# Cross-attention on one core: side units on every second step, and layer normalisation two batches ahead

## The chip, the cores and the metric

The kernel runs on one core of a Trainium2 chip. The engines named below are PE (TensorE, matrix products; PEld is its loading of the stationary operand), DVE (VectorE), ACT (ScalarE), POOL (GpSimd) and SP (SyncE, which here only issues DMA). The metric is device time in microseconds (us) of one execution.

## What is computed

Eight batches. Each has a text of 256 rows and an audio context of 1601 rows, both 256 wide, with 16 heads of 16 columns. All is in 4-byte floats.

```
a = layer_norm(ctx) * gamma + beta                 # per row of the 1601 x 256 context
Q = x @ Wq.T;  K = a @ Wk.T;  V = a @ Wv.T         # 16 heads of 16 columns
scores = Q K^T / 4, masked;  attn = softmax(scores)
out = x + tanh(gate) * (concat(attn V) @ Wo.T)
```

## The kernel before

**Steps.** The context is cut into 13 chunks of 128 rows (the last has 65), the heads into 4 quads. A batch is 4 x 13 = 52 *steps*, one quad and one chunk each. In a step PE makes the scores of the quad transposed (context rows on the partitions), in two halves A and B of 512 columns (`score`, L561, four matmuls), into two PSUM banks. ACT takes the exponential of each half into `probs` (L749). One step later PE multiplies them with V (`mix`, L601: four products of 17 columns side by side, the 17th column giving the softmax's sum) and accumulates over a quad's 13 steps in one bank, `mixed`.

**Finds.** The softmax needs each row's maximum first. 18 steps ahead of a quad's first step PE makes the same scores with the text on the partitions (`find`, L581: 32 pieces of some 400 columns per quad, so two or three a step, in three banks), and DVE reduces each piece to its maximum (`search`, L774). The maximum goes, cut in three bf16 parts, as extra rows into the score product (unit M).

**Side units.** All else that PE does hangs as a *unit* on a step, by the table `UNITS` (L84): QT and QP (transpose and project the text), XT 0 to 6 (transpose the normalised context), K 0 to 7 (two halves of four pieces, six matmuls each), V 0 to 6 (two chunks each, twelve matmuls), M 0 to 3, O 0 to 3 (transpose `mixed` at a quad's end), A and F (output projection). Units use two PSUM banks (`sides`) in turn, and each is *taken* by ACT or DVE in the program order of that engine: ACT after the step's two exponentials, DVE after the step's searches. A K unit is copied by ACT into `k_parts` (L713); DVE then subtracts that copy from the bank (L819) for the low part. XT is copied twice by ACT, as it is (`audio_t`) and rounded (`audio_hi`, L691); POOL subtracts (`audio_lo`, L313).

**Order.** PE goes through a step as `PE_ORDER = "fAfBfsm"`: find, score A, find, score B, third find, side units, then `mix` of the step before. 32 of the 52 steps carry a unit. Batch b's steps carry the whole preparation of batch b+1. A stretch b = -1 of 52 steps without scores prepares batch 0; there units may use four banks.

**Normalisation.** In batch b's steps 0 to 6 DVE takes the statistics of batch b+1 (two chunks a step, L853), and from step 11 it normalises 10 of the 13 chunks in place, POOL the other three (L330).

**DMA.** SP issues all, in the order of `body` (L410): context and text of b+1, K of quad 3, result, residual, Q, K of quads 0 to 2. K goes from `k_parts` to `k_rows` in 12 pieces of 16 partitions per quad (`load_k`, L389), once the half is taken. `k_parts` holds both halves; `v_rows` holds one batch, so V of the next is written behind the last quad's `mix` (L721).

Of the kernel before, what the change touches and what calls it, by code (L numbers as in the profile page):

```python
# [35 lines left out]
P = 128  # L36
# [6 lines left out]
TC = T // P  # L43
# [40 lines left out]
UNITS = sorted(  # L84
    [(0, "V", 6, 0), (1, "O", QUADS - 1, -1), (3, "A", 0, -1), (5, "F", 0, -1)]
    + [(SC * (q + 1) + 1, "O", q, 0) for q in range(QUADS - 1)]
    + [(SC * q + 10, "M", (q + 1) % QUADS, (q + 1) // QUADS) for q in range(QUADS)]
    + [(4, "QT", 0, 1), (8, "QP", 0, 1)]
    + [(s, "XT", n, 1) for n, s in enumerate((13, 15, 16, 17, 19, 20, 22))]
    + [(s, "K", n, 1) for n, s in enumerate((18, 21, 25, 25, 29, 30, 31, 33))]  # L90
    + [(s, "V", n, 1) for n, s in enumerate((42, 45, 46, 48, 49, 51))],
    key=lambda u: u[0],
)

FIRST_UNITS = [at for at, u in enumerate(UNITS) if u[3] == 1]
# [3 lines left out]
NORMS = {"DVE": [c for c in range(SC) if c % 4 < 3], "Pool": [c for c in range(SC) if c % 4 == 3]}  # L99
STATS_AT = {n: [2 * n + i for i in range(2) if 2 * n + i < SC] for n in range((SC + 1) // 2)}  # L100
EPS_STEP = len(STATS_AT)
AUDIO_SPLIT_STEP = 16
REFINE_STEP = EPS_STEP + 2

# [4 lines left out]
PE_ORDER = "fAfBfsm"  # L111
# [10 lines left out]

def last_first_unit(slot, before=len(UNITS)):

    return [at for at in FIRST_UNITS if first_slot(at) == slot and at < before][-1:]
# [12 lines left out]
def xattn_kernel(nc, x, ctx, mask, wq, wk, wv, wo, gamma, beta, gate, out):  # L138
    with ExitStack() as stack:
# [23 lines left out]
        v_rows = sb("v_rows", [P, SC, HEADS, HD + 1])  # L163
# [5 lines left out]
        k_parts = sb("k_parts", [P, KHALF, PARTS, S_EVEN], F32R)  # L169
# [15 lines left out]
        mask_f = k_parts[0:B, 0].rearrange("p a s -> p (a s)")[:, 0:SPAD].bitcast(F32)  # L185
        bias = k_parts[0:B, 1].rearrange("p a s -> p (a s)")[:, 0:SPAD]
        mask_t = sb("mask_t", [P, SC, B])
        mask_c = sb("mask_c", [P, SC])
# [42 lines left out]
        normed = {"Pool": sem("normed_pool"), "DVE": sem("normed_dve")}  # L231
        mask_col = sem("mask_col")
# [41 lines left out]
        def side_units(b, k):  # L274

            return [(u[1], u[2], b + u[3], at) for at, u in enumerate(UNITS)
                    if u[0] == k and 0 <= b + u[3] < B]
# [26 lines left out]
        def split_audio(engine, index):  # L304
# [50 lines left out]
        def _(sp):  # L355
# [54 lines left out]
            def body(b):  # L410
                if exists(b + 1) and b >= 0:
                    load_audio(sp, b + 1)
                    load_text(sp, b + 1)
# [626 lines left out]
```

## Time and profile before

| | |
|---|---|
| median of 3 runs | 949.36 us (937.25, 949.36, 950.92) |
| the profiled execution | 947.19 us, of which its span on the core is 945.4 |
| busy, share of the span | PE 896.3 us (95%), DVE 699.2 (74%), ACT 654.6 (69%), POOL 158.1 (17%) |
| chain that ended last | PE 76%, DVE 15%, ACT 5%, waiting for nothing shown 3% |
| DMA | 72.54 MB, mean 77 GB/s |

A timeline row reads: start, duration, engine, line, operation, tiles written and read, shape, how many; in brackets the idle time just before and who ended it. Matmuls overlap, so what one costs is read from start to start, not from its duration. A matmul row often stands for half a product: the products with `mixed` show eight matmuls a step for four in the program.

### The profile page before, as it was taken

What the parts mean: (1) busy time and instruction counts of PE and PEld (TensorE: products, weight loads), DVE (VectorE), ACT (ScalarE), POOL (GpSimd) and SP (SyncE); (2) the same over time, 40 slices, a digit from 0 to 9 for tenths busy, and PEclk for the clock granted to TensorE, in tenths of its full rate; (3) what the DMA queues carried; (4) which work ended last, traced back from release to release, by engine and by line L of the source; (5) the groups of instructions that cost most, each with busy time, mean ns of one, the idle gap of its engine ahead of it and who ended that gap; (6) DMA issues with size and microseconds to landing.
All of it is one profiled execution on the core that took longest, in us unless ns stands there. A gap on an engine that the chain in (4) does not pass through costs nothing.

```text
span 945.4 us, 20312 instructions
## 1 busy us (share of the span) xinstructions
PE 896.3 (95%) x7773; PEld 561.0 (59%) x7773; DVE 699.2 (74%) x1709; ACT 654.6 (69%) x1225; POOL 158.1 (17%) x169
## 2 busy tenths in 40 slices
PE   4599999999999999999999999999999999999997
PEld 3465566655656556665666556665566656666554
DVE  7467977688776986779776887867877797767840
ACT  4405787768777695767877696775967778676774
POOL 6500320024001230013100240022300132000000
PEclk9758999999999999999999999997999999999999
DMA  4594307542475406733175424753167430734000
GB/s 150 87 155 98 57 10 108 127 77 57 57 109 117 93 3 93 149 55 78 14 108 122 88 47 63 101 123 71 20 84 151 62 79 6 111 47 76 2 2 12
DMA packets 45409, 72.54 MB, mean 77 GB/s; under 512 B 8808, under 2 KB 39032, under 8 KB 45312
## 3 DMA queue, kind: packets, MB, share of 16 engines
q1 hardware_dynamic: 44624, 71.24, 42.4%
q8 instruction: 62, 1.02, 0.4%
q14 instruction: 35, 0.29, 0.1%
q10 hardware_dynamic: 688, 0.00, 0.0%
HBM read 25.52 MB, written 6.34 MB: 34 GB/s over the span
## 4 chain that ended last, share of the span: by engine, by line
PE 76%; DVE 15%; ACT 5%; issue 3%; DMA 1%; POOL 0%; SPq 0%; ACTq 0%; DVEq 0%; POOLq 0%
PE found L596 20%; PE mixed L613 19%; PE sides L320 16%; PE scores L575 12%; DVE piece_max L779 9%; DVE audio L330 3%; ACT probs L749 2%; PE sides L557 2%; PE sides L509 2%; PE scores L320 2%; PE sides L530 1%; DVE bn L853 1%; ACT q_rows L733 1%; DMA audio<-in_ctx 1%; PE sides L544 1%
## 5 line engine op out<-in xcount | busy, mean ns | idle before, releaser
L779 DVE TENSOR_REDUCE piece_max<-found 128x1 f32<-128x400 f32 (+2 forms) x1024 | 547.1, 566 | 136.2 <-PE found L596 128.3
L749 ACT ACTIVATE probs<-scores 128x512 f32<-128x512 f32 x832 | 454.2, 598 | 141.7 <-PE scores L575 141.0
L596 PE MATMUL found<-k_rows,q_rows 52*128 52x400 f32 (+1 forms) x1024 | 366.3, 403 | 19.1 <-DVE piece_max L779 10.1
L575 PE MATMUL scores<-q_rows,k_rows 52*128 52x256 f32 x1664 | 337.2, 318 | 6.0 <-ACT probs L749 5.3
L596 PEld LDWEIGHTS found<-k_rows,q_rows 52*128 52x128 f32 x1024 | 191.4, 189 | 207.3 <-DVE piece_max L779 127.8
L613 PE MATMUL mixed<-probs,v_rows 128*17 128x256 f32 x3328 | 267.4, 389 | 0.4 <-ACT probs L749 0.4
L575 PEld LDWEIGHTS scores<-q_rows,k_rows 52*128 52x128 f32 x1664 | 221.6, 187 | 32.6 <-ACT probs L749 22.7
L613 PEld LDWEIGHTS mixed<-probs,v_rows 128*17 128x17 f32 x3328 | 59.3, 95 | 70.1 <-issue 34.4
L724 ACT ACTIVATE v_rows<-sides,mask_c 128x256 f32<-128x256 f32 (+1 forms) x96 | 40.8, 472 | 66.0 <-PE sides L320 48.3
L979 POOL COPY v_rows<-mask_c 128x32 f32<-128x32 f32 (+1 forms) x56 | 14.0, 259 | 425.1 <-PE mixed L613 425.0
L819 DVE TENSOR_TENSOR k_parts<-sides,k_parts 128x400 fp32r<-128x400 f32 (+2 forms) x60 | 34.5, 575 | 50.4 <-ACT k_parts L713 50.4
L313 POOL TENSOR_TENSOR audio_lo<-audio_t,audio_hi 128x512 fp32r<-128x512 f32 (+1 forms) x49 | 53.0, 1081 | 107.6 <-ACT audio_hi L691 107.6
L320 PE MATMUL sides<-w_hi,audio_hi 128*128 128x256 f32 (+1 forms) x192 | 59.3, 309 | 0.0
L320 PE MATMUL sides<-w_hi,audio_lo 128*128 128x256 f32 (+1 forms) x192 | 54.3, 283 | 0.0
L320 PE MATMUL sides<-w_lo,audio_hi 128*128 128x256 f32 (+1 forms) x192 | 54.2, 282 | 0.0
L713 ACT ACTIVATE k_parts<-sides 128x400 fp32r<-128x400 f32 (+2 forms) x60 | 31.2, 520 | 29.2 <-PE sides L320 29.2
L320 PE MATMUL sides<-audio_hi,w_hi 128*128 128x400 f32 (+1 forms) x120 | 47.5, 396 | 0.0
L853 DVE BATCH_NORM_STATS2 bn<-audio 128x6 f32<-128x256 f32 (+1 forms) x104 | 42.6, 415 | 3.2 <-DMA audio<-in_ctx 3.1
L691 ACT ACTIVATE audio_t<-sides,beta_c,gamma_c 128x512 f32<-128x512 f32 (+1 forms) x59 | 41.3, 701 | 1.7 <-DVE audio_lo L313 1.4
L320 PE MATMUL sides<-audio_lo,w_hi 128*128 128x400 f32 (+1 forms) x120 | 42.4, 353 | 0.0
L320 PE MATMUL sides<-audio_hi,w_lo 128*128 128x400 f32 (+1 forms) x120 | 42.1, 351 | 0.0
L995 POOL TENSOR_TENSOR rstd<-var_eps,minus_half 128x13 f32<-128x13 f32 x8 | 19.6, 2454 | 133.9 <-DVE var_eps L862 133.9
(100 smaller groups left out, 739.8 us busy)
## 6 DMA issues: line engine op xcount, KB each, us to landing
k_rows<-k_parts SPq DMA_DIRECT2D x384, 100.1 KB
audio<-in_ctx SPq DMA_DIRECT2D x24, 512.0 KB, 5.5
q_rows<-q_scratch SPq DMA_DIRECT2D x48, 128.0 KB, 4.3
q_scratch<-q_parts SPq DMA_DIRECT2D x8, 512.0 KB, 3.0
text<-in_x SPq DMA_DIRECT2D x8, 256.0 KB, 6.7
residual<-in_x SPq DMA_DIRECT2D x8, 256.0 KB, 2.9
out_dram<-result SPq DMA_DIRECT2D x8, 256.0 KB, 2.2
k_rows<-bias_scratch SPq DMA_DIRECT2D x64, 13.0 KB
```

Source lines behind the costliest of these rows:

```text
L313: engine.tensor_tensor(audio_lo[where], whole, audio_hi[where].bitcast(F32), ALU.subtract).then_inc(audio_low, 1)
L320: mm = nc.tensor.matmul(out, stationary(a, i), moving(b, i), start=(at == 0), stop=(at == len(products) - 1))
L575: mm = nc.tensor.matmul(scores[:, at % SCORE_BANKS, T * j:T * (j + 1)], k_rows[first:first + ALL_ROWS, 2 * q + j, P * c:P * (c + 1)], q_ro ...
L596: nc.tensor.matmul(found[:, at % FOUND_BANKS, 0:hi - lo], q_rows[first:first + ALL_ROWS, b % 2, pair, P * c:P * (c + 1)], k_rows[first:fir ...
L613: mm = nc.tensor.matmul(mixed[32 * j:32 * j + HD + 1, 0:T], v_rows[:, c, QUAD * q + j, :], probs[:, k % PROBS, T * at:T * (at + 1)], start ...
L691: last = nc.scalar.activation(tile, side[:, frm:frm + width], ACT.Identity, bias=beta_c[:, i:i + 1], scale=gamma_c[:, i:i + 1])
L713: nc.scalar.activation(k_parts[:, half, 0, lo:hi], side[:, 0:hi - lo], ACT.Copy)\
L724: last = nc.scalar.activation(v_rows[0:rows, c, :, 0:HD], side[0:rows, D * (c % 2):D * (c % 2 + 1)].rearrange("p (h d) -> p h d", d=HD), A ...
L749: nc.scalar.activation(probs[:, k % PROBS, 2 * T * half:2 * T * (half + 1)], scores[:, at % SCORE_BANKS, :], ACT.Exp)\
L779: nc.vector.tensor_reduce(piece_max[:, q % 2, TC * j + c, piece:piece + 1], found[:, at % FOUND_BANKS, 0:width], AX.X, ALU.max).then_inc(f ...
L819: nc.vector.tensor_tensor(k_parts[:, half, 1, lo:hi], side[:, 0:hi - lo], k_parts[:, half, 0, lo:hi].bitcast(F32), ALU.subtract)\
L853: nc.vector.bn_stats(bn[0:rows, c, :], audio[0:rows, c, :]).then_inc(stats, 1)
```

## The change

- `UNITS` is now made from a table `SIDES`: units stand on odd steps alone (1 to 49, 25 of them). V is 13 units of one chunk, QP two of one half, F two of one text tile; M 1 and M 2 stand behind QP 1 and F 1.
- A step's order on PE is find, score A, find, score B, third find, `mix`, side units: `mix` stands ahead of the units.
- Statistics of batch b+2 are taken in batch b's steps 20 to 33, one chunk a step. POOL normalises all 13 chunks (DVE for batch 0 alone, in one go).
- For batches 1 to 7 ACT copies XT once; POOL makes `audio_hi` from `audio_t`, then `audio_lo`.
- `v_rows` has two buffers, its mask column is written in one POOL instruction a batch, and ACT scales V by `mask_t` directly.
- `k_parts` holds one half: ACT waits with a half's first piece for the loads of the other half.
- SP loads context and text two batches ahead, and places them ahead of Q and K.

```diff
+SIDES = {
+    1: "O3- XT0 XT1", 3: "A0- QT0", 5: "XT2 XT3", 7: "XT4 XT5", 9: "XT6 QP0", 11: "QP1 M1",
+    13: "K0", 15: "O0 K1", 17: "K2", 19: "K3", 21: "F0-", 23: "F1- M2",
+    25: "V0 V1", 27: "O1 V2", 29: "V3 V4", 31: "V5", 33: "V6 V7", 35: "M3 V8",
+    37: "K4", 39: "K5", 41: "O2 K6", 43: "K7", 45: "V9 V10", 47: "V11", 49: "M0 V12",
+}
...
-PE_ORDER = "fAfBfsm"
+PE_ORDER = "fAfBf"
...
-        v_rows = sb("v_rows", [P, SC, HEADS, HD + 1])
+        v_rows = sb("v_rows", [P, 2, SC, HEADS, HD + 1])
...
-        k_parts = sb("k_parts", [P, KHALF, PARTS, S_EVEN], F32R)
+        k_parts = sb("k_parts", [P, PARTS, S_EVEN], F32R)
...
             def body(b):
-                if exists(b + 1) and b >= 0:
-                    load_audio(sp, b + 1)
-                    load_text(sp, b + 1)
                 if exists(b):
                     load_k(b, QUADS - 1)
+                if exists(b + 2):
+                    load_text(sp, b + 2)
+                    load_audio(sp, b + 2)
+                if exists(b + 1):
+                    load_q(b + 1)
+                    load_k(b + 1, 0)
...
-                        if what == "s":
-                            for kind, index, n, at in side_units(b, k):
-                                free_side(b, at)
-                                unit(kind, index, n, at)
...
-                        if what == "m" and k > 0 and exists(b):
-                            mix(b, k - 1)
-                        if what == "m" and k == 0 and exists(b - 1):
-                            mix(b - 1, STEPS - 1)
+                    for step in MIXES.get(k, ()):
+                        of = b - (k == 0)
+                        if exists(of):
+                            mix(of, step)
+                    for kind, index, n, at in side_units(b, k):
+                        free_side(b, at)
+                        unit(kind, index, n, at)
...
-                        for q in (2 * half, 2 * half + 1):
-                            if n > 0:
-                                act.wait_ge(quad_in[q], DMA * QUAD_DMAS * n)
...
+                        for q in (2 * (1 - half), 2 * (1 - half) + 1):
+                            wait(act, quad_in[q], DMA * QUAD_DMAS * (n + half))
...
             def body(b):
                 for k in range(STEPS):
...
-                    pieces = normalisation(b, k)
+                    pieces = normalisation(b + 2, k)
...
+                if exists(b + 2):
+                    power(b + 2)
+                    pool.wait_ge(rstd_ready, b + 3)
+                    for c in range(SC):
+                        normalise(nc.gpsimd, c)
```

The first place is PE around a K unit in a batch (`sides` written from `audio` parts and weights; `mixed` is the product with V). Before, around K 6:

```order
L596 MATMUL found<-k_rows,q_rows 128x400
L320 MATMUL sides<-audio_hi,w_hi 128x400
L320 MATMUL sides<-audio_lo,w_hi 128x400
L320 MATMUL sides<-audio_hi,w_lo 128x400
L320 MATMUL sides<-audio_hi,w_hi 128x400
L320 MATMUL sides<-audio_lo,w_hi 128x400
L320 MATMUL sides<-audio_hi,w_lo 128x400
L613 MATMUL mixed<-probs,v_rows 17x256 x4
```

And now, around K 2:

```order
L626 MATMUL mixed<-probs,v_rows 17x256 x4
L338 MATMUL sides<-audio_hi,w_hi 128x400
L338 MATMUL sides<-audio_lo,w_hi 128x400
L338 MATMUL sides<-audio_hi,w_lo 128x400
L338 MATMUL sides<-audio_hi,w_hi 128x400
L338 MATMUL sides<-audio_lo,w_hi 128x400
L338 MATMUL sides<-audio_hi,w_lo 128x400
L608 MATMUL found<-k_rows,q_rows 128x400
```

The products with V have gone from behind the unit to ahead of it; the next step's find follows the unit at once.

The second place is DVE over steps 13 to 18 now (`piece_max` is a search, `k_parts` the subtraction of a K unit, `mixed_sb` the copy of a quad's sums that frees `mixed`):

```order
L788 TENSOR_REDUCE piece_max<-found 128x1 x5
L828 TENSOR_TENSOR k_parts<-sides,k_parts 128x402
L949 COPY mixed_sb<-mixed 128x256
L788 TENSOR_REDUCE piece_max<-found 128x1 x5
L840 RECIPROCAL inv_sum<-sides 128x8
L843 TENSOR_TENSOR attn<-sides,inv_sum 128x2x64
L828 TENSOR_TENSOR k_parts<-sides,k_parts 128x400
L788 TENSOR_REDUCE piece_max<-found 128x1 x5
```

Before, a quad's copy stood without a K subtraction in front:

```order
L779 TENSOR_REDUCE piece_max<-found 128x1 x11
L937 COPY mixed_sb<-mixed 128x256
L779 TENSOR_REDUCE piece_max<-found 128x1 x3
L830 RECIPROCAL inv_sum<-sides 128x8
L833 TENSOR_TENSOR attn<-sides,inv_sum 128x2x64
```

So the copy that the next step's `mix` needs is now queued behind the K subtraction at step 13, and likewise at step 39.

The third place is SP at the start. Before, Q of batch 0 followed the setup:

```order
L369 DMA bias_scratch<-k_parts 8x1664
L375 DMA q_scratch<-q_parts 128x4x256
L385 DMA q_rows<-q_scratch 16x8x256 x6
L399 DMA k_rows<-k_parts 16x1601 x12
```

Now:

```order
L387 DMA bias_scratch<-v_rows 8x1664
L369 DMA text<-in_x 128x2x256
L358 DMA audio<-in_ctx 128x4x256 x3
L364 DMA audio<-in_ctx 65x256
L393 DMA q_scratch<-q_parts 128x4x256
L403 DMA q_rows<-q_scratch 16x8x256 x6
L417 DMA k_rows<-k_parts 16x1601 x12
```

Text and context of batch 1 have moved ahead of Q and K of batch 0.

## Rows read from the trace of the kernel before

**Rows 1.** Who waited for whom: us in total, times, longest us.

```profile
PEld found L596 <- DVE piece_max L779: 127.8, 306, 0.9
...
PE found L596 <- DVE piece_max L779: 10.1, 31, 0.5
```

**Rows 2.** Chain that ended last: the QP units of batches 3 to 5 (start, us).

```profile
429.38 1.94 PE sides L530 x8
...
538.66 1.94 PE sides L530 x8
...
652.51 1.94 PE sides L530 x8
```

**Rows 3.** Timeline of PE, batch 3, steps 28 to 34 (K units at 29, 30, 31, 33).

```profile
471.51 0.45 PE L596 MATMUL found<-k_rows,q_rows 52*128 52x400 f32 x1
...
473.60 0.34 PE L596 MATMUL found<-k_rows,q_rows 52*128 52x400 f32 x1
...
475.17 0.63 PE L613 MATMUL mixed<-probs,v_rows 128*17 128x256 f32 x8
475.73 0.44 PE L596 MATMUL found<-k_rows,q_rows 52*128 52x400 f32 x1
...
478.20 0.45 PE L596 MATMUL found<-k_rows,q_rows 52*128 52x402 f32 x1
...
480.84 0.45 PE L596 MATMUL found<-k_rows,q_rows 52*128 52x400 f32 x1
...
482.57 0.50 PE L575 MATMUL scores<-q_rows,k_rows 52*128 52x256 f32 x2
...
484.85 0.45 PE L596 MATMUL found<-k_rows,q_rows 52*128 52x402 f32 x1
...
485.38 0.34 PE L596 MATMUL found<-k_rows,q_rows 52*128 52x400 f32 x1
485.65 0.63 PE L613 MATMUL mixed<-probs,v_rows 128*17 128x256 f32 x8
```

**Rows 4.** Timeline of PE, batch 3, steps 45 to 48 (V at 45, 46, 48).

```profile
503.88 0.34 PE L596 MATMUL found<-k_rows,q_rows 52*128 52x400 f32 x1
...
505.76 0.63 PE L613 MATMUL mixed<-probs,v_rows 128*17 128x256 f32 x8
...
509.09 0.45 PE L596 MATMUL found<-k_rows,q_rows 52*128 52x402 f32 x1
...
513.43 0.45 PE L596 MATMUL found<-k_rows,q_rows 52*128 52x400 f32 x1
```

**Rows 5.** Timeline of ACT, batch 3, step 32: its two exponentials.

```profile
481.44 1.09 ACT L749 ACTIVATE probs<-scores 128x512 f32<-128x512 f32 x2 [0.54 <-PE scores L575]
```

**Rows 6.** Timeline of DVE, batch 3, behind unit K 7.

```profile
484.94 0.57 DVE L819 TENSOR_TENSOR k_parts<-sides,k_parts 128x399 fp32r<-128x399 f32 x1 [1.18 <-ACT k_parts L713]
485.43 0.57 DVE L779 TENSOR_REDUCE piece_max<-found 128x1 f32<-128x402 f32 x1
```

**Rows 7.** Timeline of ACT, batch 3: one copy of an XT unit.

```profile
439.89 0.78 ACT L691 ACTIVATE audio_t<-sides,beta_c,gamma_c 128x512 f32<-128x512 f32 x1
```

**Rows 8.** Groups by line and shape: count | busy us, mean ns | idle before.

```profile
L313 POOL TENSOR_TENSOR audio_lo<-audio_t,audio_hi 128x512 fp32r<-128x512 f32 x42 | 49.9, 1188 | 86.9 <-ACT audio_hi L691 86.9
...
L330 POOL TENSOR_SCALAR audio<-audio,mean_var,rstd 128x256 f32<-128x256 f32 x21 | 25.7, 1231 | 24.5 <-DVE rstd L886 24.5
```

**Rows 9.** Timeline of DVE at the start: the first searches.

```profile
49.05 11.17 DVE L779 TENSOR_REDUCE piece_max<-found 128x1 f32<-128x402 f32 x23 [8.29 <-PE found L596]
```

**Rows 10.** Timeline of PE at the start: first finds, first scores.

```profile
48.34 1.00 PE L596 MATMUL found<-k_rows,q_rows 52*128 52x402 f32 x3 [8.73 <-issue]
...
81.56 0.50 PE L575 MATMUL scores<-q_rows,k_rows 52*128 52x256 f32 x2
```

**Rows 11.** Page: granted TensorE clock in 40 slices of 23.6 us, in tenths.

```profile
PEclk9758999999999999999999999997999999999999
```

**Rows 12.** Groups by shape, DVE, 330 to 351 us: searches beside busy POOL.

```profile
L779 DVE TENSOR_REDUCE piece_max<-found 128x1 f32<-128x400 f32 x12 | 6.5, 566 | 0.1
```

## What I expected before the run

> **What bounds the kernel now.** The page says that PE is busy for 95% of the span, so the first view is who PE waits for. Its loads waited 127.8 us for DVE's searches (306 times, 0.9 at most), but its matmuls only 10.1 us [rows 1]: most of the first number lies under the matmuls of the step before. The second view is the chain that ended last; the same unit, QP, stands on it in each batch, and its starts give the period of a batch: 538.66 - 429.38 = 109.28 us, and 652.51 - 538.66 = 113.85 for the next [rows 2]. Third, the timeline of PE within a batch, since a share of busy time hides what a step is made of. Steps come in pairs of five finds (two and three). Two steps that both stand behind a side step take 478.20 - 475.73 = 2.47 and 480.84 - 478.20 = 2.64 with a K unit each [rows 3]. What a K unit costs is read inside one step: third find to `mix` is 475.17 - 473.60 = 1.57, and the same stretch without a unit is 485.65 - 485.38 = 0.27 [rows 3]; so K costs 1.30. V by the same reading costs 505.76 - 503.88 - 0.27 = 1.61 [rows 4].
>
> Less the units, the two steps behind side steps cost 1.17 + 1.34 = 2.51. Pairs in which the second step does not follow a side step cost more: 475.73 - 471.51 - 1.30 = 2.92, and 513.43 - 509.09 - 1.61 = 2.73 [rows 3, 4]. The reason is the loop through ACT: half B of a step may not be written until the exponential of the last B has been read. The two exponentials that start at 481.44 end at 481.44 + 1.09 = 482.53 [rows 5], and the scores of B start at 482.57 [rows 3]. A side unit hides this wait; a step without one ahead of it pays (2.92 + 2.73) / 2 - 2.51 = 0.32. So the bound is PE with its units in side steps, and PE, ACT and two banks in turn elsewhere.
>
> **The change, part by part.** Terms are per batch first; seven batches carry side units beside scores.
>
> *Fewer side steps.* 32 become 25. Seven more steps do not follow a side step: 7 x 0.32 = **+2.2**. Against it, each group of units has an entry cost. V is twelve matmuls of 256 columns (3072), K six of 400 (2400); 1.61 - 1.30 = 0.31 for 672 columns makes 2400 worth 1.11, and leaves 0.19 of K's 1.30. Seven entries fewer: 7 x 0.19 = **-1.3**. The matmuls themselves are the same number.
>
> *Statistics and normalisation.* DVE did both in steps 0 to 20, where its queue of searches runs late. Now 13 statistics lie singly in steps 20 to 33, POOL normalises, and ACT copies XT once instead of twice: seven copies of 0.78 fewer [rows 7], on an engine that the loop above needs. What the removed stalls are worth is bounded by 10.1 / 7 = 1.4 (matmul waits) and 127.8 / 7 = 18.3 (load waits) [rows 1]. I take twice the lower, **-2.9**: most load waits are covered, and only 20 of 52 steps are relieved.
>
> *The K turn.* Before, `mix` stood between a K unit and the next find. Behind K 7 the next find starts at 484.85 [rows 3], `mix` takes 475.73 - 475.17 = 0.56 [rows 3], so K ended at E = 484.29. ACT copies, DVE, which waited for that copy, subtracts at 484.94, and its first search behind it starts at 485.43 [rows 6], E + 1.14, and frees its bank one pitch later: 23 searches took 11.17, 0.486 each [rows 9], so E + 1.62. In the new order the next step starts at E. K units stand on steps of two finds, the step behind has three; with three banks the first of these three is wanted again by the step after, which without a wait would start 1.34 behind E (the three-find step above). So it waits 1.62 - 1.34 = 0.28, and 6 of 8 K units pay this. At steps 13 and 39 a quad has ended: DVE's copy of `mixed` stands behind the K subtraction, and the next step's `mix` waits for it. It is no longer than a search (256 columns against 400), so it ends by E + 1.14 + 0.49 = 1.63, while `mix` would start near E + 1.34 - 0.56 = 0.78: 0.85 each. What is behind the waiting `mix` is all of PE's program. 6 x 0.28 + 2 x 0.85 = **+3.4**; it can be 0 if ACT and DVE reach the unit sooner than in that row.
>
> Sum per batch 2.2 - 1.3 - 2.9 + 3.4 = +1.4, times seven **+9.8**.
>
> *The start.* K 0 of batch 0 now stands behind all seven XT units rather than four. Three units with two ACT copies of 0.78 each [rows 7] (POOL's subtraction, 1.19 [rows 8], lies beside them) put off K 3 and with it the first finds by 4.7: from 48.34, ahead of which PE stood idle for 8.73 while K was loaded [rows 10], to 53.04. Then the new wait: `k_parts` holds one half, so ACT may write K 4 only when quads 0 and 1 are in `k_rows`. Quad 1 is loaded behind quad 0; it comes between 0 and one such idle time, 8.73, later, and I take the whole, as its DMAs queue behind quad 0's: 61.8. Of the 44 finds of this stretch some ten are through by then, 34 remain: copy and subtraction 1.1 (E + 1.14 above), 34 x 0.486 = 16.5, four subtractions of 0.57, and a step of 1.5 to the first scores: 83.2 against 81.56 [rows 10], **+1.6** (from -3, if batch 1's normalisation in one go frees DVE early, to +5, the whole shift).
>
> *The clock.* The period from 538.66 to 652.51 is 4.6 us longer than the one before it [rows 2], and the page shows a granted clock of 0.7 in the 28th slice (637 to 661 us) beside 0.9 around it [rows 11]: a stretch at the lower level, 1.2 GHz. It followed steps 2 to 4 of a batch, in which PE starved behind DVE's statistics. Those statistics are moved away, so I take it as gone: **-4.5** (a choice; 0 if it comes anywhere else).
>
> *At nothing.* POOL's 13 normalisations take 13 x 1.23 = 16 us [rows 8], and lie two batches ahead. POOL's rounding of XT has no row; between the normalise of 256 columns (1.23) and twice that it adds 9 to 17 us to seven subtractions of 1.19 [rows 8], 17 to 26 us from step 1 on, and the first parts are wanted by K 0 at step 13, some 26 us in. That just holds; without that cover K 0 is late by what is missing. Context two batches ahead and Q behind it are transfers with over ten steps to spare. V's second buffer and the mask column drop waits that the page puts off PE's path.
>
> POOL beside DVE could cost too: but twelve searches beside a busy POOL took 566 ns [rows 12], and one with POOL idle 0.57 us [rows 6], so I put nothing. The Trainium skill, "GPSIMD Engine Reference", section 1 (Specifications), says that POOL shares its SBUF interfaces with DVE and contends with DVE instructions of two SBUF inputs or in a two-port mode; a search reads PSUM and has one input, so by that rule the trace agrees, and only normalising beside other DVE work could tell.
>
> **The sum.** 947.19 (the profiled execution: span 945.4 and 1.8 around it) + 1.6 + 9.8 - 4.5 = **954.1 us**, against a median shown of 949.36: no change that a measurement could tell, as about 2% (930.4 to 968.3) is what this kernel's runs can separate.
>
> **The rivals.**
> *Faster.* The K turn doesn't bind, because DVE, relieved of statistics, reaches the subtraction earlier, and the start doesn't move: 7 x (1.4 - 3.4) = -14.0, 947.19 - 14.0 - 4.5 = 928.7. For it: 74% busy DVE has room. Against: the subtraction waited for ACT, not for a late DVE [rows 6].
> *Slower.* `mix` now stands directly ahead of a unit: 17 columns side by side in the array, then the full 128. In the trace a unit always followed a find. If that turn costs an entry more, 0.2 (near the 0.19 above), on 25 steps of seven batches: 35 us, 954.1 + 35 = 989. It decides from (968.3 - 954.1) / 175 = 0.08 us a step. For it: the units' entry of 0.19 shows that a turn costs something. Against: each step has as many turns as before, in another order. The Trainium skill, "TensorEngine Tiling (Array Packing)", Tiling Modes, Key Properties, says that changing the tiling mode drains TensorE; by that rule both orders drain alike, and no row here shows the new turn.
> *Nothing shows.* The gains and the K turn cancel and the clock falls somewhere else: 947.
> *POOL slows DVE.* The three subtractions of K 5 to 7, beside POOL's normalising, take twice their 0.57: 7 x 3 x 0.57 = 12, so 966. The searches beside POOL speak against it [rows 12].
>
> **Chances.** My forecast 0.42 (its own range 942, with half of the K turn, to 962, with the start at +5 and no gain from the clock), faster 0.2, slower 0.2, nothing 0.13, POOL 0.05. The predicted time is that of the likeliest. The range 929 to 985 leaves out about half of the faster and half of the slower case. Most of the faster case lies under 930.4: 0.18 with a tail of the first; the slower one and a tail above 968.3 make 0.22; 0.60 remains.
>
> **What would show it.** First scores near 83.2. QP or K periods near 110.7 in every batch without a longer one. In the waits, PE's finds behind DVE on steps 14 and 40, and `mix` waiting for the copy there, by 0.8. A side step from `mix` to first unit matmul no longer than from find to unit before; if it is longer by 0.1 or more, the slower rival has it. POOL near 40% busy and DVE lower. Wrong it would be if starved steps appear near step 13 (POOL late with XT), or if the stalls taken away from steps 0 to 20 were worth several times 2.9.

## The result, and the profile after

The changed kernel takes 994.87 us (median of four, 994.69 to 995.32) against 945.43 (937.25 to 950.92): 1.053 times as long, 95% interval 1.044 to 1.062. I had forecast 954.1 and no measurable change, with a range up to 985; it is outside. Each experiment below is one execution unless a range is given: its readings rest on stretches of its trace, and its total is set beside that of the changed kernel, whose four executions differ by 0.6 us.

The page of the changed kernel (busy time of each engine; the granted clock in 40 slices of 24.8 us; the chain that ended last, by engine), and who PE waited for (us, times, longest):

```profile
PE 915.9 (92%) x7773; PEld 568.9 (57%) x7773; DVE 680.7 (69%) x1656; ACT 633.3 (64%) x1177; POOL 257.0 (26%) x232
...
PEclk8655899999999999999999999999999999999975
...
PE 77%; DVE 9%; ACT 8%; issue 2%; SPq 2%; DMA 1%; POOL 0%; ACTq 0%; POOLq 0%
```

```profile
PE found L608 <- DVE piece_max L788: 19.0, 53, 0.8
PE mixed L626 <- ACT probs L757: 11.7, 14, 0.8
```

The waits of matmuls behind DVE's searches went from 10.1 us, 31 times [rows 1], to 19.0, 53 times, and a new one came, `mix`, 14 times, which is twice in each of seven batches. The clock is low for longer in the start (slices 2 to 5) and falls at the end; where before was low in the middle, at the 28th slice [rows 11], after is not.

First finds and first scores of the changed kernel, to be set beside [rows 10]:

```profile
59.22 1.00 PE L608 MATMUL found<-k_rows,q_rows 52*128 52x402 f32 x3 [7.93 <-issue]
...
100.98 0.55 PE L587 MATMUL scores<-q_rows,k_rows 52*128 52x256 f32 x1
```

The busy time in four stretches says where the time went (columns: stretch, then its length, PE, PEld, DVE, ACT, POOL busy, granted clock, DMA). Changed kernel: finds of the start, a batch, the last batch in two parts:

```profile
59.00:101.00 42.00, 36.89 (x109) 23.80 (x109) 25.01 (x59) 5.58 (x11) 21.68 (x16) 0.50 0.50 70
440.77:554.18 113.41, 108.64 (x974) 67.48 (x970) 82.23 (x204) 77.66 (x146) 33.54 (x32) 1.00 0.44 79
894.07:954.50 60.43, 58.96 (x585) 33.47 (x581) 47.86 (x110) 45.06 (x84) 0.00 (x0) 1.00 0.19 31
954.50:980.40 25.90, 25.90 (x170) 11.57 (x170) 0.92 (x3) 14.61 (x28) 0.00 (x0) 0.50 0.00 1
```

The kernel before, the same stretches:

```profile
48.34:81.56 33.22, 31.43 (x126) 22.05 (x126) 22.72 (x50) 5.38 (x12) 0.00 (x0) 0.65 0.95 173
412.27:521.56 109.29, 107.14 (x973) 66.78 (x970) 85.60 (x211) 80.86 (x152) 19.14 (x21) 1.00 0.45 82
854.07:932.86 78.79, 77.53 (x749) 43.22 (x745) 48.41 (x111) 60.43 (x112) 0.45 (x2) 1.00 0.13 22
```

The profiled executions differ by 994.89 - 947.19 = 47.7 us:

| part, from first scores to first scores | before | after | difference | forecast |
|---|---|---|---|---|
| start | 81.56 | 100.98 | +19.4 | +1.6 |
| batches 0 to 6 | 772.5 | 793.1 | +20.6 | +5.3 (9.8 - 4.5) |
| last batch, to the start of its last step's scores | 78.8 | 85.2 | +6.4 | 0 |
| end | 12.5 + 1.8 | 13.8 + 1.8 | +1.3 | 0 |

### The profile page after: what moved, and what is told of

Its sections match the earlier page's. It is cut to its first block, busy times and chain, and to the rows that moved or that the text cites. A ratio compares the mean times of both kernels' runs of the same rounds, so it can differ in the third digit from the quotient of the medians.

```text
span 993.1 us, 20297 instructions
## 1 busy us (share of the span) xinstructions
PE 915.9 (92%) x7773; PEld 568.9 (57%) x7773; DVE 680.7 (69%) x1656; ACT 633.3 (64%) x1177; POOL 257.0 (26%) x232
## 4 chain that ended last, share of the span: by engine, by line
PE 77%; DVE 9%; ACT 8%; issue 2%; SPq 2%; DMA 1%; POOL 0%; ACTq 0%; POOLq 0%
PE mixed L626 20%; PE found L608 19%; PE sides L338 16%; PE scores L587 13%; DVE piece_max L788 4%; ACT k_parts L723 3%; ACT probs L757 3%; DVE k_parts L828 2%; PE sides L525 2%; PE sides L569 2%; SPq L417 2%; PE sides L544 1%; ACT q_rows L741 1%; PE sides L557 1%; PE scores L338 1%
## 5 line engine op out<-in xcount | busy, mean ns | idle before, releaser
L788 DVE TENSOR_REDUCE piece_max<-found 128x1 f32<-128x400 f32 (+2 forms) x1024 | 540.1, 565 | 144.6 <-PE found L608 139.5
L587 PE MATMUL scores<-q_rows,k_rows 52*128 52x256 f32 x1664 | 345.4, 324 | 6.1 <-ACT probs L757 5.8
L626 PE MATMUL mixed<-probs,v_rows 128*17 128x256 f32 x3328 | 267.3, 394 | 11.7 <-ACT probs L757 11.7
L587 PEld LDWEIGHTS scores<-q_rows,k_rows 52*128 52x128 f32 x1664 | 224.4, 190 | 36.4 <-ACT probs L757 24.6
L348 POOL TENSOR_SCALAR audio<-audio,mean_var,rstd 128x256 f32<-128x256 f32 x91 | 109.6, 1225 | 27.3 <-DVE rstd L890 27.3
L626 PEld LDWEIGHTS mixed<-probs,v_rows 128*17 128x17 f32 x3328 | 56.0, 96 | 82.9 <-issue 35.5
L734 ACT ACTIVATE v_rows<-sides,mask_t 128x256 f32<-128x256 f32 (+1 forms) x97 | 46.1, 475 | 59.2 <-PE sides L338 58.8
L338 PE MATMUL sides<-w_hi,audio_hi 128*128 128x256 f32 (+1 forms) x194 | 61.0, 315 | 0.0
L338 PE MATMUL sides<-w_lo,audio_hi 128*128 128x256 f32 (+1 forms) x194 | 54.8, 283 | 0.0
L338 PE MATMUL sides<-w_hi,audio_lo 128*128 128x256 f32 (+1 forms) x194 | 54.7, 282 | 0.0
L972 POOL MEMSET q_rows<- 3x2048 f32 x16 | 28.8, 1798 | 86.6 <-PE scores L587 86.0
L338 PE MATMUL sides<-audio_hi,w_hi 128*128 128x400 f32 (+1 forms) x120 | 48.0, 400 | 0.0
L338 PEld LDWEIGHTS sides<-w_hi,audio_hi 128*128 128x128 f32 (+1 forms) x194 | 36.1, 186 | 19.8 <-issue 18.2
L741 ACT ACTIVATE q_rows<-sides 3x512 fp32r<-3x512 f32 x62 | 36.6, 590 | 16.4 <-PE sides L551 15.7
```

The lines of the kernel that those rows point to most:

```text
L338: mm = nc.tensor.matmul(out, stationary(a, i), moving(b, i), start=(at == 0), stop=(at == len(products) - 1))
L348: engine.tensor_scalar(audio[:, c, :], audio[:, c, :], mean_var[:, c, 0:1], rstd[:, c:c + 1], ALU.subtract, ALU.mult).then_inc(normed, 1)
L587: mm = nc.tensor.matmul(scores[:, at % SCORE_BANKS, T * j:T * (j + 1)], k_rows[first:first + ALL_ROWS, 2 * q + j, P * c:P * (c + 1)], q_ro ...
L626: mm = nc.tensor.matmul(mixed[32 * j:32 * j + HD + 1, 0:T], v_rows[:, b % 2, c, QUAD * q + j, :], probs[:, k % PROBS, T * at:T * (at + 1)] ...
L734: nc.scalar.activation(v_rows[0:rows, n % 2, index, :, 0:HD], side[0:rows, 0:D].rearrange("p (h d) -> p h d", d=HD), ACT.Copy, scale=mask_ ...
L741: last = nc.scalar.activation(q_rows[rows, n % 2, 2 * index:2 * index + 2, :].rearrange("p h t -> p (h t)"), side[rows, :], ACT.Copy)
```

## Experiments on the batch: the order on PE

The place is steps 13 to 17 of a batch. Timeline of PE in the changed kernel, batch 3 (a unit K 0 ends at 471.06, K 1 at 476.07; L338 is a unit, L626 `mix`):

```profile
471.06 0.45 PE L608 MATMUL found<-k_rows,q_rows 52*128 52x400 f32 x1
...
472.76 0.63 PE L626 MATMUL mixed<-probs,v_rows 128*17 128x256 f32 x8 [0.83 <-ACT probs L757]
...
476.07 0.44 PE L608 MATMUL found<-k_rows,q_rows 52*128 52x400 f32 x1
...
476.86 0.63 PE L626 MATMUL mixed<-probs,v_rows 128*17 128x256 f32 x8
477.83 0.45 PE L608 MATMUL found<-k_rows,q_rows 52*128 52x400 f32 x1 [0.34 <-DVE piece_max L788]
...
478.74 0.63 PE L626 MATMUL mixed<-probs,v_rows 128*17 128x256 f32 x8
479.30 0.45 PE L338 MATMUL sides<-audio_hi,w_hi 128*128 128x400 f32 x1
```

And of DVE, the same steps:

```profile
471.70 0.58 DVE L828 TENSOR_TENSOR k_parts<-sides,k_parts 128x402 fp32r<-128x402 f32 x1 [2.13 <-ACT k_parts L723]
472.20 0.41 DVE L949 COPY mixed_sb<-mixed 128x256 f32<-128x256 f32 x1
472.53 2.49 DVE L788 TENSOR_REDUCE piece_max<-found 128x1 f32<-128x399 f32 x5
```

Both waits of the prediction are there. `mix` at 472.76 comes 1.70 behind the unit's end (the row names ACT, but this `mix` multiplies the `probs` of the step before; what it lacks is the copy of `mixed`, which ends at 472.20 + 0.41 = 472.61, and in the next run, where 0.28 of this wait is left, the row names the copy). The find at 477.83 comes 1.76 behind the unit's end at 476.07, where the next run has 1.35. The slower rival is not there: from `mix` to a unit 479.30 - 478.74 = 0.56, and `mix` costs 0.56 ahead of a find [rows 3]. The rule of the Trainium skill that the rival was set beside ("TensorEngine Tiling (Array Packing)", Tiling Modes, Key Properties), that a change of tiling mode drains TensorE, would cost both orders the same; the rows show no difference between them, and no drain by itself.

In this batch five steps wait like the one at 477.83 (16, 18, 38, 42 and 44, each 1.75 or 1.76 in place of 1.35), and `mix` waits twice, at steps 14 and 40 (2.26 and 2.25 in place of the 1.35 that the run with K taken late has below). Step 20, behind K 3, has two finds and not three, so that its turn shows a step later.

**Units ahead of `mix` again.**

```diff
-                    for step in MIXES.get(k, ()):
-                        ...
                     for kind, index, n, at in side_units(b, k):
                         ...
+                    for step in MIXES.get(k, ()):
+                        ...
```

> The changed kernel with one thing undone: PE goes through the side units of a step ahead of `mix`, as before. Theory (the K turn): the waits of 0.4 at steps 16, 18, 42, 44 and of 0.9 at steps 14 and 40 come from the next find standing directly behind a K unit. With `mix` between them again they go: about 3.9 us less a batch, 7 x 3.9 = 27, so about 968 us in place of 994.9, first scores unchanged at 101. Rival (the waits belong to the table of units and to ACT's copies, not to the order on PE): the periods stay within 0.5 us of 113.4 and the time above 991. The first slower rival of the prediction (a unit right behind `mix` pays 0.2 for the change of shape) would give at most 35 us back with the distance from `mix` to unit shrinking; the trace of the changed kernel has 0.55 there, as from `mix` to find, so nothing is expected of it.

Measured: 951.86 us, 43 less than the changed kernel. Rows: the find behind the next step's `mix` comes at 462.51, and that step, which starts at 461.16, has its 1.35; what is left is 0.28 of waiting for the copy at step 14.

```profile
457.83 0.62 PE L626 MATMUL mixed<-probs,v_rows 128*17 128x256 f32 x8 [0.28 <-DVE mixed_sb L949]
...
461.16 0.45 PE L608 MATMUL found<-k_rows,q_rows 52*128 52x400 f32 x1
...
462.51 0.45 PE L608 MATMUL found<-k_rows,q_rows 52*128 52x400 f32 x1
```

```profile
427.03:535.41 108.38, 105.79 (x972) 67.00 (x969) 81.66 (x204) 78.36 (x146) 33.57 (x32) 1.00 0.46 82
860.07:937.84 77.77, 76.59 (x744) 42.45 (x740) 48.95 (x113) 59.09 (x110) 0.00 (x0) 1.00 0.14 24
```

The batch went from 113.4 to 108.4 (5.1 in the mean of the seven), more than the 3.9 that I had counted, and 7.5 more came in the last batch (below); first scores came 2 us later, at 102.9. The rest of the change (table of units, statistics, XT) is worth something after all: 108.4 is 0.9 under before's 109.3.

**DVE takes K a step later**, the order on PE left as changed.

```diff
                     for unit in side_units(b, k):
-                        take(*unit)
+                        if b == -1 or unit[0] != "K":
+                            take(*unit)
+                    for unit in side_units(b, k - 1):
+                        if b >= 0 and unit[0] == "K":
+                            take(*unit)
```

> The changed kernel, but in batches with scores DVE subtracts a K unit one step later, behind the searches of the next step and ahead of that step's copy of `mixed`. PE's order stays. Theory (the K turn is a matter of DVE's queue: searches and the copy of `mixed` stand behind a subtraction that waits for ACT): the waits at steps 14 to 20 and 38 to 44 go, 3.9 us a batch, about 968 us. Rival (PE waits for the side bank or for ACT, not for DVE's queue): no gain, or a loss where the next unit finds its bank taken; 994 or more.

Measured: 964.09 us; a batch 109.1. Searches no longer stand behind a subtraction that waits for ACT, the next step's three run at once, and `mix` doesn't wait:

```profile
458.02 1.54 DVE L788 TENSOR_REDUCE piece_max<-found 128x1 f32<-128x399 f32 x3 [1.21 <-PE found L608]
459.48 0.57 DVE L828 TENSOR_TENSOR k_parts<-sides,k_parts 128x402 fp32r<-128x402 f32 x1
```

```profile
427.27:536.38 109.11, 107.72 (x973) 68.01 (x970) 82.11 (x204) 77.59 (x146) 33.55 (x32) 1.00 0.47 82
```

So of the 5.1, 4.3 is DVE's queue behind K, which was the mechanism of the prediction (3.4 there). The other 0.8 is a balance of gains and losses at many steps, and only part of it has a shown cause, the same turn with ACT. Its timeline at steps 5 and 6 of the changed kernel: two copies of XT stand in front of the exponentials, which then end at 455.51, and PE's scores of step 7 wait for them; from the scores of step 6 to those of step 7 it takes 1.66, and only 1.25 with `mix` behind the unit. Two such waits of PE's scores for ACT, 0.6 in sum, stand in a batch of this kernel and of the run with K taken late, and none in the run with units first.

```profile
453.08 1.45 ACT L704 ACTIVATE audio_t<-sides,beta_c,gamma_c 128x512 f32<-128x512 f32 x2 [0.67 <-PE sides L525]
454.43 1.08 ACT L757 ACTIVATE probs<-scores 128x512 f32<-128x512 f32 x2
```

**The order alone, in the kernel before.**

```diff
-PE_ORDER = "fAfBfsm"
+PE_ORDER = "fAfBfms"
```

> The kernel before with one thing of the change: `mix` ahead of the side units on PE. Theory (the order makes the turn, whatever the table): eight K units a batch pay 0.3 to 0.9 each and XT, QP and O units something in ACT's queue, 3.5 to 5 us a batch, so 7 x 3.5 to 5 = 25 to 35: 972 to 982 us against 947.5; the start stays at 81.6. Rival (only the new table's spacing makes the waits): within 5 us of before.

Measured: 960.84 us (before in the same set of runs: 941.66; the profiled run of before: 947.19). A batch takes 112.1, 2.9 more than before, with the start where it was (81.7). The sign is right, the size under what I expected: behind K 7 the turn shows as expected (step 34: 1.76 in place of 1.36), but behind the other K units of that table the next step has a unit of its own or only two finds, and pays nothing. Of the rest some 1.1 lies at steps 10 to 20, among M and XT units, and 1.4 in small parts over the batch; I did not follow them up.

```profile
417.13:529.27 112.14, 109.00 (x969) 67.72 (x969) 84.50 (x211) 80.60 (x152) 19.25 (x21) 1.00 0.45 79
```

## Experiments on the start

**POOL's fills.** The change dropped a line that I had not priced: before, POOL filled `k_rows` of quads 1 to 3 only behind the normalisation of twelve of batch 0's thirteen chunks. The changed kernel's DVE beside POOL at the start:

```profile
16.74 0.17 DVE L886 TENSOR_TENSOR newton<-newton,var_eps 128x13 f32<-128x13 f32 x1
16.95 2.40 DVE L888 TENSOR_SCALAR newton<-newton 128x13 f32<-128x13 f32 x1
...
19.59 2.80 DVE L348 TENSOR_SCALAR audio<-audio,mean_var,rstd 128x256 f32<-128x256 f32 x1
...
22.31 3.03 DVE L348 TENSOR_SCALAR audio<-audio,mean_var,rstd 128x256 f32<-128x256 f32 x1
...
26.52 0.40 DVE L348 TENSOR_SCALAR audio<-audio,mean_var,rstd 128x256 f32<-128x256 f32 x1
```

```profile
16.45 8.75 POOL L977 MEMSET k_rows<- 128x3328 f32 x3
```

POOL's three fills end at about 19.4, 22.3 and 25.2; each of DVE's three long instructions ends with one of them. From 25.88 on they have 0.40.

The trace of the kernel before had this price already, and I had not seen it. There the thirteenth chunk's instruction met the first fill, which began at 21.45, and took 3.18, while the twelve ahead of it had 0.41 each:

```profile
21.31 3.18 DVE L330 TENSOR_SCALAR audio<-audio,mean_var,rstd 128x256 f32<-128x256 f32 x1
```

```diff
                 if n == 0:
+                    pool.wait_ge(normed, SC)
                     for q in range(1, QUADS):
                         ones_of_k(q)
```

> The changed kernel, but POOL fills `k_rows` of quads 1 to 3 (three instructions of 2.9 us) only when DVE has normalised batch 0; before had such a wait, the change dropped it. Theory (POOL's fills hold DVE's TENSOR_SCALAR back until each fill ends: 2.40, 2.80 and 3.03 us for three of them, 0.17 and 0.40 for others): these three shrink to 0.2 and 0.4, the first product of XT moves from 26.4 to about 19, first finds from 59.2 to about 52, first scores from 101 to 94, the time to about 988. Rival (DVE was slow for another reason, or something else sets the first finds): the three instructions stay as long, or the first finds stay at 59.

Measured: 985.76 us, 9.1 less. The same instructions have 0.17 and 4.29 / 13 = 0.33:

```profile
16.44 0.17 DVE L888 TENSOR_SCALAR newton<-newton 128x13 f32<-128x13 f32 x1
...
16.86 4.29 DVE L348 TENSOR_SCALAR audio<-audio,mean_var,rstd 128x256 f32<-128x256 f32 x13
```

```profile
50.96 1.00 PE L608 MATMUL found<-k_rows,q_rows 52*128 52x402 f32 x3 [7.69 <-issue]
...
91.99 0.55 PE L587 MATMUL scores<-q_rows,k_rows 52*128 52x256 f32 x1
```

First finds come 8.3 earlier than 59.22, first scores 9.0 earlier. The Trainium skill, "GPSIMD Engine Reference", section 1 (Specifications), says that POOL contends with DVE instructions in a two-port mode or with two SBUF inputs. The long TENSOR_SCALAR instructions would be its first case, but no trace shows the mode in which they ran. Its second case is not seen beside a fill, which reads nothing from SBUF: the TENSOR_TENSOR with two SBUF inputs at 16.74 took 0.17 beside the same fill, so there the measurement decides.

**K 0 to 3 earlier.**

```diff
+FIRST_STEPS = {"QT0": 0, "QP0": 0, "QP1": 0, "K0": 6, "K1": 8, "K2": 10, "K3": 10}
...
-WEIGHTS_STEP = 12
+WEIGHTS_STEP = 4
```

> The changed kernel, but in the stretch ahead of batch 0 the units K 0 to 3 stand between the XT units (K 0 behind XT 3, K 1 behind XT 5, K 2 and 3 behind XT 6) and the split of the weights ahead of them, nearly as before. Theory (K 0 behind all seven XT units is part of the late start): K 3 is taken some 4 us earlier than 46.7, first finds and scores too, the time about 991. Rival (ACT's fourteen copies of XT set the time when K 3 is taken wherever K stands): less than 1 us.

Measured: 1001.33 us, worse by 6.4. K 3 was taken 4 us earlier, as meant (42.65), but SP's queue shows what I had overlooked, although I had shown its order: the context of batch 1 stands ahead of Q, waits for the last XT, and Q's store then shares the DMA with 1.6 MB: from the store to the rows it takes 8.2, and 2.9 in the run below, which has Q first (29.36 to 32.27).

```profile
37.84 1.47 SPq L366 DMA_DIRECT2D audio<-in_ctx  x3
...
39.88 0.37 SPq L401 DMA_DIRECT2D q_scratch<-q_parts  x1
48.05 2.71 SPq L411 DMA_DIRECT2D q_rows<-q_scratch  x6
```

**Q and K of batch 0 first on SP**, with K early.

```diff
+                if b == -1:
+                    load_q(0)
+                    load_k(0, 0)
                 if exists(b + 2):
                     load_text(sp, b + 2)
                     load_audio(sp, b + 2)
...
```

> The run with K 0 to 3 early in the start stretch, and on SP's queue Q and K of quad 0 of batch 0 ahead of text and context of batch 1 (as before). The run without the second edit took K 3 at 42.7, earlier as it should, but its Q rows were issued only at 48.1, behind context loads that waited for the last XT at 37.8, and its first find moved from 59.2 to 65.8. Theory (SP's order is a term of its own: Q and K of batch 0 stand behind 1.6 MB of context): Q rows are issued before 43, first find at 42.7 + 12.4 = 55, first scores near 97, time about 990. Rival (K's own load got slower, since it falls together with other transfers, whatever stands ahead of it): first find still past 62, time about 998.

Measured: first find at 54.64, as expected, but first scores at 105.57 and 999.49 us. Now DVE's statistics of batch 1, which stand ahead of the searches in its program, wait for the context:

```profile
57.86 0.75 DVE L876 BATCH_NORM_STATS2 bn<-audio 128x6 f32<-128x256 f32 x2 [15.32 <-DMA audio<-in_ctx]
```

So context ahead of Q costs one thing, and behind K another; Q, context, K, which the best version below has, avoids both.

**V 8 to 12 ahead of the finds, K 4 to 7 behind them** (in the trace behind 42 of 45), and nothing else.

```diff
+FIRST_STEPS = {"QT0": 0, "QP0": 0, "QP1": 0, "V8": 33, "V9": 33, "V10": 33, "V11": 33, "V12": 33,
+               "K4": 50, "K5": 50, "K6": 50, "K7": 50}
...
```

> The changed kernel; in the start stretch alone V 8 to 12 stand ahead of the finds, while quad 0 is loaded, and K 4 to 7 together behind 39 of the 44 finds. Theory (small units between the finds are what kept this stretch at half clock and DVE's queue in turns): first finds unchanged near 59, but first scores 30 to 32 us behind them in place of 41.8, near 90, time about 984. Rival (the late first find and the POOL fills are the whole start; the order of the stretch does not matter): first scores stay near 100.

Measured: 986.86 us. From first find to first scores 30.2 us in place of 41.8. Batch 0 then takes 3.7 more, with a mean granted clock of 0.93 in place of 0.97, so that 8 of the 11.6 us remain. The whole stretch, and the finds ahead of the K units alone:

```profile
59.30:89.46 30.16, 28.11 (x78) 17.67 (x79) 25.01 (x59) 3.20 (x6) 21.67 (x16) 0.59 0.23 36
59.30:81.13 21.83, 21.39 (x51) 11.57 (x51) 20.54 (x50) 0.53 (x1) 17.90 (x14) 0.50 0.31 49
```

One half of the theory fails: finds alone stay at half clock too (0.50 in the second row), and the clock rises only among the K units. What the order gives is overlap. Finds alone run near DVE's pace, 37 in 19.40 us of the PE timeline, 0.52 each. In the changed kernel PE makes the units between finds at half clock (0.50 from end to end, first row of the stretches above), V 8 to 12 in 7.5 us and K 4 to 7 in 9.2, read from start to start, and meanwhile DVE has nothing to search: it is busy for 25.0 of the 42.0 us. Put ahead of the finds, the five V units cost nothing, since PE waits there for the load of K; put together, the four K units take 6.0. That is 10.7 of the 11.6. The turn of the batch comes once more as well (PE waits 0.72 for a search behind a K unit), but it is the smaller part:

```profile
75.18 1.18 PE L608 MATMUL found<-k_rows,q_rows 52*128 52x400 f32 x2 [0.72 <-DVE piece_max L788]
```

## Experiments on the last batch

After 60 us of the last batch the clock falls to the lower level and stays there (the row at 954.50 above); the rest, up to the last step's scores, takes 24.8.

**The order in the last batch alone** put back:

> The changed kernel, with side units ahead of `mix` in the last batch alone. Both runs that kept the new order on PE ended at half clock from the middle of the last batch on (85.2 us for its 52 steps), the one with the old order did not (77.8). Theory (the order within the last batch does it): its 52 steps take about 78, the time is about 987. Rival (the state that PE comes with decides, or where the batch falls in time): they take 85, the time stays at 994.

Measured: 992.47 us, the batch 84.3: it fell all the same, 60.8 us in. The rival holds. Of the profiled runs without extra work, the kernel before, the same with `mix` first, the one with units first and the best version below keep their clock through the batch; the other eight fell 60.1 to 61.5 us into it, two of them with units ahead of `mix` there. The order on PE does not decide it.

**One product more in each of its steps.**

```diff
+                    if b == B - 1 and k > LAST_SEARCH + 2:
+                        ...
+                        nc.tensor.matmul(found[:, k % FOUND_BANKS, 0:D], w_hi[:, 0, 0, 0:P], w_hi[:, 0, 1, :],
+                                         start=True, stop=True)
```

> The changed kernel, with one product of 256 columns more in each step of the last batch from step 36 on (its result is used nowhere). In the changed kernel the granted clock fell 60 us into the last batch, whose 52 steps took 85.2 us. Theory (PE has too little to do once finds and units are over): the clock stays or falls later, the batch takes 78 to 80, the time is 988 to 990. Rival (the wait for the last maximum ahead of step 36 makes it fall, whatever follows): it falls at the same place and the batch takes 85 or more.

Measured: 987.14 us; with more work for PE the batch takes 80.5, at full clock:

```profile
954.50:974.74 20.24, 20.24 (x181) 10.15 (x173) 0.93 (x3) 14.20 (x27) 0.00 (x0) 1.00 0.00 1
```

So in this one run more work for PE, once finds and units are over, kept the clock. That PE's lack of work there is a part of the cause is likely, but it is not the whole: four kernels kept their clock without the extra products. What tips it in one kernel and not in the other was not found.

## The two versions with everything undone

**The first** had units ahead of `mix`, K taken late, POOL's wait, K early, Q and K first on SP, and DVE's split of Q and the weights in its wait for POOL.

> All undone that cost: side units ahead of `mix`, DVE takes K a step later, POOL's fills wait for the normalisation of batch 0, K 0 to 3 between the XT units, Q and K of batch 0 first on SP, DVE takes QP and splits the weights while POOL makes the reciprocal root. What is left of the change: units on odd steps, statistics and normalisation two batches ahead, XT rounded by POOL, V in two buffers, K parts in half the space. Theory: start as before up to the first find (48.5), the find stretch 3 us shorter than 41 by taking K late, so first scores at 86 to 87; period 108.3 less 0.35 at steps 14 and 40, 107.6; last batch 77.8; 86.5 + 7 x 107.6 + 77.8 + 15 = 932 us. Rival (the gains share one cause and don't add): 940 to 947.

Measured: 952.85 us; neither case. First finds at 44.96, earlier than before, but DVE waited for the context till 48.60 and searched from 55.67, the stretch stayed near half clock (0.54 granted; first scores at 93.59), a batch took 108.6 (taking K late gains nothing where units stand ahead of `mix`) and the last batch fell (84.5).

**The second** keeps units ahead of `mix`, POOL's wait, DVE's early splits and K 0 to 3 early, has Q, context, K on SP, and V 8 to 12 ahead of, K 4 to 7 behind the finds.

> Side units ahead of `mix`, POOL's fills behind the normalisation, DVE takes QP and splits the weights in its wait for POOL, Q of batch 0 ahead of the context of batch 1 on SP (but K behind it, since DVE's statistics of batch 1 stand ahead of the searches and waited for that context in the run with everything undone), and in the start stretch K 0 to 3 between the XT units, V 8 to 12 while quad 0 is loaded, K 4 to 7 together behind 39 of the 44 finds. Theory (in the start stretch the clock stays at half because small units between finds leave PE waiting for DVE; finds alone go at DVE's 0.49): first find at 46, 44 finds 21.5, four K units 4.4 to 8, first scores at 73 to 78; period 108.3; last batch 77.8 or, at half clock, 84.5: 924 to 936 us, 0.98 to 0.99 of before. Rival (the stretch is bound by what PE has to do at half clock whatever its order: 44 finds of 0.59 and four K units of 2): first scores at 82 or later and 938 or more.

Measured: 924.49 us (923.16 to 929.61), 0.979 of before (0.973 to 0.984) and 70 us under the changed kernel. Start, batch, last batch:

```profile
46.58:77.02 30.44, 28.39 (x78) 17.96 (x79) 25.02 (x59) 3.20 (x6) 21.68 (x16) 0.58 0.27 39
400.09:508.37 108.28, 105.69 (x974) 66.94 (x970) 81.63 (x204) 78.33 (x146) 33.56 (x32) 1.00 0.46 83
833.01:910.76 77.75, 76.56 (x743) 42.44 (x739) 48.96 (x113) 59.07 (x110) 0.00 (x0) 1.00 0.14 24
```

First scores came in the range of the theory, but not for its reason: from 46.58 to 67.78, where the finds run alone, the granted clock is 0.50 here too.

With the extra product in its last batch:

> The run with the dense start, and one product of 256 columns more behind each step's `mix` in the last batch once its finds are over (its result is used nowhere). Theory (the clock falls some 60 us into the last batch because PE has too little to do when finds and units are over, and falls or not by how that meets the clock's control): with the extra products the last 26 us stay at full clock, the last batch takes 78 to 79; against the other run 6 us less where that one fell, 0 to 2 more where it did not. Rival (the fall has to do with the wait for the last maximum at step 36, or with what came before): the clock falls all the same, and the batch takes 85 or more.

Measured: 927.68 us (926.44 to 931.64). The version without had not fallen in its profiled run, so this says only that the products cost some 2 us (80.0 against 77.75 in that batch); the rival was not put to the test here, but by the run on the changed kernel above.

## Why the prediction was wrong

*What bounds the kernel*: right. The loop through ACT and the banks is what the side steps hide, and the waits appeared where a queue got longer.

*Fewer side steps, stalls removed* (2.2 - 1.3 - 2.9 = -2.0 a batch): the sign holds, the size was half. With the old order on PE a batch takes 108.3 to 108.4 against 109.3, -0.9. I didn't split the three terms by runs. One can be read: with units first, a pair of steps of which the second does not follow a side step takes 465.18 - 461.16 = 4.02 with one K unit (steps 16 and 17), 2.72 without the 1.30 of the unit: 0.21 above the 2.51, and not 0.32. In the changed order the three came to next to nothing: with K taken late 109.1, -0.2, and a part of the loss is the waits for ACT behind XT units (1.66 at step 6).

*The K turn*: the mechanism and the queue are as predicted (1.76 against 1.62 behind the unit's end for the find, 1.70 against 1.63 for `mix`); mis-sized, 4.3 measured against 3.4. Five finds pay 0.41 where I had six at 0.28 (K 3 has a step of two finds behind it), and the two `mix` 0.9 where I had 0.85. What I left out is that the same turn holds for what ACT takes; the order on PE cost 0.8 more than DVE's queue, of which the waits for ACT are a part. Together the period came to 113.4 and not 110.7: 2.7 x 7 = 19 us.

*The clock in the middle*: right in sign, cause not shown. No low stretch between 108 and 954 us, and batches 1 to 5 have equal lengths (113.41 to 113.52). But the kernel before with `mix` first, which has its statistics in the old place, has no such long stretch either (one batch of 113.62 beside 112.14, clock 0.98), so part of this may be luck.

*The start*: the step that failed most, +1.6 against +19.4. First finds came 10.9 later: 8.3 by POOL's fills, priced at nothing; the other 2.6 I put down to K 0 behind all XT units, priced at 4.7 and not run alone. From there to first scores it took 41.8, and 33.2 before: 8.5 more, where the prediction's 53.0 to 83.2 has 30.2, which is 3 less. It priced the place of K on PE, but not three other parts of the change. POOL's dropped wait (9.0) is in the diff; I had read POOL beside DVE only from searches, which read PSUM [rows 12], and took that for all of DVE's work, though the row at 21.31 stood in the same trace. The units among the finds (11.6, of which batch 0 takes 3.7 back) I priced by the number of searches at DVE's pace, as if PE's units lay under them at any clock; they don't, and take 16.7 us of PE while DVE stands idle. (The stretch has 45 finds, not the 44 that I went by.) Before's own row was a run of 23 finds without a unit between [rows 9]. SP's order I showed and didn't price: it cost little as the kernel stands, and would have cost more with K in its old place. The wait for the other half of `k_parts`, which I did price, is not in the trace: ACT's copy of K 4 waited for PE.

```profile
68.37 0.51 ACT L723 ACTIVATE k_parts<-scores 128x402 fp32r<-128x402 f32 x1 [4.46 <-PE scores L338]
```

*The last batch*: not in the sum at all, and +6.4. I left it out as having no units of a next batch; its clock fell, for a cause that stays open.

*The rivals*: slower by a change of shape between `mix` and a unit, excluded by 0.56 against 0.56. The outcome was slower for another reason. POOL did slow DVE, but in the start and not in the searches or K subtractions.

## What to carry to other kernels

A unit whose result another engine must take should have work behind it on PE that does not need that engine: the order of two pieces within a step was worth 5 us of a batch of 113, and all the rest of the change 0.9. Of a change that rewrites a stretch which runs once, go through each dropped wait and each queue as for the loop, engine by engine; the start held 19 of 48 us here. A price read from one kind of instruction (a search that reads PSUM) is no price for another on the same engine. And a unit between two finds costs PE its full time when the engine that takes the finds has nothing else queued.

## What the runs showed of the hardware

A DVE TENSOR_SCALAR from SBUF to SBUF stood still until the POOL fill beside it ended: 2.40 us in place of 0.17 (128x13), 2.80 and 3.03 in place of 0.40 (128x256), and 3.18 in place of 0.41 in the kernel before, while a TENSOR_TENSOR beside the same fill had its 0.17. PE's granted clock fell to the lower level 60 us into the last batch in kernels whose last batch holds the same products as that of others which kept it, and in the one run that tried it on such a kernel, one product of 256 columns more in each step kept it up.
